# A second, channel-major load of x in place of TensorE's turns, and three gate banks

## What was changed

The host passes x a second time, with channels on the partitions (`xt`), and both layouts are loaded, each in three slots. TensorE no longer turns x; ScalarE makes the whole first half, its rounded high part and the second half straight from the loaded layout, each scaled by the gain. VectorE's low part reads the loaded layout too, and stands ahead of logit 1. The two banks of the turns are freed: one becomes a third gate bank (steps 0 to 6), the other keeps the small turned rows. The columns for the statistics stand on both sides of the weights, and each batch multiplies only those it needs. VectorE's variance has one operation fewer, `bg1` enters its bank by a copy of ScalarE, and the order of the last batch differs: tanh ahead of the last square, the variance ahead of the combination, one scaled tile on VectorE.

```diff
-WARM_UP, WARM_UP_SQUARES, WARM_UP_POWER = 26, 14, 20
+WARM_UP, FILL_V, FILL_A, WARM_UP_SQUARES, WARM_UP_POWER = 24, 3, 4, 14, 20
...
-        x_sb = sb("x_sb", [P, SLOTS + 1, TILES, D])
+        x_sb = sb("x_sb", [P, X_SLOTS, TILES, D])
+        xt_sb = sb("xt_sb", [P, X_SLOTS, KB, TOKENS])
...
-        turn, h_bank, e_bank = bank[0:2], bank[2:4], bank[4:8]
-        lhs_bank = turn[1][:, 0:P]
+        spare, e_bank = bank[0], bank[4:8]
+        h_bank = [bank[2], bank[3], spare]
+        lhs_bank = bank[1][:, 0:P]
         gain_bank = [e_bank[2], e_bank[3]]
         def e_pair(b, u, j):
-            return (turn[0], e_bank[2])[j] if b == BATCH - 1 else e_bank[2 * u + j]
+            return (spare, e_bank[2])[j] if b == BATCH - 1 else e_bank[2 * u + j]
+        def h_at(n):
+            return n % len(h_bank) if n < (BATCH - 1) * TILES else (n + 1) % 2
+        def h_last(n):
+            return max((m for m in range(n) if h_at(m) == h_at(n)), default=-1)
...
+        def gate_cols(b):
+            return slice(b - b % 2, W_END) if b < SIDE else slice(W_AT, W_END + 2 + (b - SIDE + 1) // 2 * 2)
...
+            sp.dma_start(xt_sb[:, 0], xt_v[0]).then_inc(xt_loaded[0], 16)
+            sp.dma_start(wg_a[:].rearrange("p k e -> p (k e)"), wga).then_inc(s_wga, 16)
+            sp.dma_start(wg_x[:, :, W_AT:W_END], wgx.rearrange("p (k e) -> p k e", k=KB)).then_inc(s_wgx, 16)
+            sp.dma_start(wg2_sb[:], wg2.to_broadcast([P, D])).then_inc(s_wg2, 16)
+            sp.dma_start(xt_sb[:, 1], xt_v[1]).then_inc(xt_loaded[1], 16)
             sp.dma_start(x_sb[:, 0], x_v[0]).then_inc(x_loaded[0], 16)
-            sp.dma_start(wg_a[:].rearrange("p k e -> p (k e)"), wga).then_inc(s_wga, 16)
-            sp.dma_start(wg_x[:, :, 0:D], wgx.rearrange("p (k e) -> p k e", k=KB)).then_inc(s_wgx, 16)
-            sp.dma_start(wg2_sb[:], wg2.to_broadcast([P, D])).then_inc(s_wg2, 16)
+            sp.wait_ge(xt_loaded[0], 16)
             sp.dma_start(x_sb[:, 1], x_v[1]).then_inc(x_loaded[1], 16)
-            sp.wait_ge(x_loaded[0], 16)
-            sp.dma_start(x_sb[:, SLOTS], x_v[SLOTS]).then_inc(x_loaded[0], 16)
             sp.wait_ge(gain_rows_ready, 1)
             sp.dma_start(rows_dram, gain_rows[HALF:BATCH]).then_inc(gain_rows_stored, 16)
+            sp.dma_start(xt_sb[:, 2], xt_v[2]).then_inc(xt_loaded[2], 16)
+            sp.dma_start(x_sb[:, 2], x_v[2]).then_inc(x_loaded[2], 16)
             def step(s, u):
                 if s == 2:
                     sp.wait_ge(gain_rows_stored, 16)
                     sp.dma_start(xg_gain[:, HALF:BATCH], rows_dram.unsqueeze(0).to_broadcast([P, BATCH - HALF, D])).then_inc(late_gains_loaded, 16)
-                if later(s, 1) and has(s, -2):
-                    sp.wait_ge(xT_psum, (s + 1) * KB)
-                    sp.wait_ge(xg_ready, s + 1)
-                    sp.dma_start(x_sb[:, u], x_v[s + 2]).then_inc(x_loaded[u], 16)
+                nxt = s + 2
+                if X_SLOTS <= nxt < BATCH:
+                    sp.wait_ge(xT_ready, s)
+                    sp.wait_ge(k1_ready, max(s - 1, 0))
+                    sp.wait_ge(xT_hi_ready, max(s - 1, 0))
+                    sp.wait_ge(xT_lo_ready, max(s - 1, 0))
+                    sp.dma_start(xt_sb[:, x_slot(nxt)], xt_v[nxt]).then_inc(xt_loaded[x_slot(nxt)], 16)
+                    sp.wait_ge(xg_ready, s * XG_PIECES)
+                    sp.dma_start(x_sb[:, x_slot(nxt)], x_v[nxt]).then_inc(x_loaded[x_slot(nxt)], 16)
...
-            def scaled_x(b, u, turn_of):
-                pool.wait_ge(x_loaded[u], turn_of)
-                pool.tensor_tensor(xg[:, b], x_sb[:, x_slot(b, u)],
-                                   xg_gain[:, b:b + 1].to_broadcast([P, TILES, D]), ALU.mult).then_inc(xg_ready, 1)
+                pool.memset(lhs[:, u, MU_ROWS:L_ROWS], 1.0).then_inc(cleared, 1)
+            def scaled_x(b):
+                pool.wait_ge(x_loaded[x_slot(b)], nth_load(b))
+                step_of = TILES // XG_PIECES
+                for i in range(0, TILES, step_of):
+                    at = slice(i, i + step_of)
+                    pool.tensor_tensor(xg[:, b, at], x_sb[:, x_slot(b), at],
+                                       xg_gain[:, b:b + 1].to_broadcast([P, step_of, D]), ALU.mult).then_inc(xg_ready, 1)
...
-            def evacuate(b, k, to):
-                act.wait_ge(xT_psum, b * KB + k + 1)
-                nc.scalar.activation(to, turn[k][:], ACT.Copy, scale=gain[:, k, b:b + 1]).then_inc(xT_ready, 1)
+            def scaled(b, k, to):
+                return nc.scalar.activation(to, xt_sb[:, x_slot(b), k], ACT.Copy, scale=gain[:, k, b:b + 1])
+            def whole_k0(b, o):
+                act.wait_ge(xt_loaded[x_slot(b)], nth_load(b))
+                if b >= SLOTS:
+                    act.wait_ge(e_ready, (b - 1) * PAIR)
+                scaled(b, 0, xT[:, o, 0]).then_inc(xT_ready, 1)
+            def high_k0(b, o):
+                act.wait_ge(xt_loaded[x_slot(b)], nth_load(b))
+                scaled(b, 0, xT_hi[:, o]).then_inc(xT_hi_ready, 1)
+            def whole_k1(b, o):
+                scaled(b, 1, xT[:, o, 1]).then_inc(k1_ready, 1)
             act.wait_ge(table_loaded, 1)
+            act.wait_ge(s_bg1, 2 * 16)
+            act.wait_ge(bias_bank_open, 1)
+            nc.scalar.activation(h_bank[1][:, 0:D], bg1_lanes[:], ACT.Copy).then_inc(bg1_ready, 1)
...
-            evacuate(0, 0, xT[:, 0, 0])
+            whole_k0(0, 0)
+            scaled(0, 1, xT[:, 0, 1]).then_inc(first_k1_ready, 1)
...
-                    evacuate(s + 1, 0, xT[:, o, 0])
-                    act.wait_ge(xT_ready, (s + 1) * KB)
-                    nc.scalar.activation(xT_hi[:, o], xT[:, o, 0], ACT.Copy).then_inc(xT_hi_ready, 1)
+                    high_k0(s + 1, o)
                     tile(1)
-                    evacuate(s + 1, 1, xT[:, o, 1])
+                    whole_k0(s + 1, o)
                     tile(2)
+                    whole_k1(s + 1, o)
                     square(0, s, u)
                     square(1, s, u)
                     tile(3)
...
                     square(2, LAST, o)
+                    tanh()
                     square(3, LAST, o)
-                    tanh()
                 else:
-                    scaled_last(PAIR)
                     rows_high(LAST)
                     scaled_last(PAIR + 1)
...
-            dve.wait_ge(xT_psum, KB)
-            nc.vector.tensor_scalar(xT[:, 0, 1], turn[1][:], gain[:, 1, 0:1], None, ALU.mult).then_inc(first_k1_ready, 1)
...
                 def low_part():
                     b = s + 1
                     dve.wait_ge(xT_hi_ready, b)
-                    nc.vector.scalar_tensor_tensor(xT_lo[:, o], turn[0][:], gain[:, 0, b:b + 1], xT_hi[:, o].bitcast(f32),
+                    nc.vector.scalar_tensor_tensor(xT_lo[:, o], xt_sb[:, x_slot(b), 0], gain[:, 0, b:b + 1], xT_hi[:, o].bitcast(f32),
                                                    ALU.mult, ALU.subtract).then_inc(xT_lo_ready, 1)
...
+                def scaled_last(i):
+                    dve.wait_ge(xg_ready, BATCH * XG_PIECES)
+                    dve.wait_ge(pt_ready, BATCH)
+                    nc.vector.tensor_scalar(xp[:, i - PAIR], xg[:, LAST, i], pt[:, u, i:i + 1], None, ALU.mult).then_inc(xp_ready[0], 1)
...
                     logit(0)
                     if first:
+                        low_weights()
                         x_gains(0)
                     if done:
                         combine(0)
                         combine(1)
+                    if s < LAST:
+                        low_part()
                     logit(1)
                     if s == 1:
                         bracket_rows(2)
                         bracket_rows(3)
+                    if first:
+                        x_gains(1)
                     if done:
                         combine(2)
                         combine(3)
-                    if s < LAST:
-                        low_part()
-                    if first:
-                        x_gains(1)
-                        low_weights()
                     logit(2)
                     if s == LAST:
                         rows_split(s - 1)
                 elif s == LAST + 1:
                     logit(3, LAST, o)
+                    variance()
                     combine(0)
                     combine(1)
-                    variance()
                     combine(2)
                     combine(3)
                 else:
+                    scaled_last(PAIR)
                     rows_split(LAST)
...
+            mm(h_bank[1][:, 0:D], ones_b[:], ones_b[:].unsqueeze(1).to_broadcast([P, D // P, P]), start=True, stop=True).then_inc(bias_bank_open, 1)
...
+            warm_up(FILL_V)
...
-            def turn_block(slot, k):
-                for i in range(TILES):
-                    last = mm(turn[k][:, i * P:(i + 1) * P], x_sb[:, slot, i, k * P:(k + 1) * P], ident,
```

(143 more changed lines are left out.)

90 lines of the change are left out of this document (41 added, 49 removed).

## The program it belongs to

```python
# x: (8, 512, 256); noise (cond): (8, 256); fallback_idx: (8,); D = 256
mask = (noise < 0.8); where a whole row is zero, mask[row, fallback_idx] = 1
x = x + mask[:, None, :] * x                      # each channel times 1 or 2 ("gain")
v = noise @ Wv.T + bv
attn_b = broadcast(v @ Wo.T + bo)                 # one row for each batch
h1 = gelu(concat([x, attn_b], -1) @ Wg1.T + bg1)
g = sigmoid(h1 @ Wg2.T + bg2)                     # one number for each token
fused = g * attn_b + (1.0 - g) * x
out = x + layernorm(fused) * gamma + beta
```

## The kernel as it stood

| what | value |
|---|---|
| median of 2 runs | 75.17 us (73.28 and 77.07) |
| profiled execution, its own time | 72.3 us |
| span of the profile | 70.5 us |
| TensorE matmul, busy | 63.6 us (90%) |
| VectorE, busy | 49.9 us (71%) |
| ScalarE, busy | 50.5 us (72%) |
| GpSimd, busy | 38.6 us (55%) |
| DMA | 10.38 MB, mean 147 GB/s |
| granted TensorE clock, mean | 0.994 |
| TensorE's share of the chain that ended last | 76% |

### One profiled run, no edit

The page is one execution under the profiler, slowest core; times in us unless marked ns, Lnnn a source line. Parts: engine busy times, 40 slices in busy tenths (PEclk is TensorE's granted clock), DMA queues, the critical chain, the costliest instruction groups (busy, mean ns, idle before and its releaser), DMA issues.

```text
span 70.5 us, 1543 instructions
## 1 busy us (share of the span) xinstructions
PE 63.6 (90%) x459; PEld 57.3 (81%) x459; DVE 49.9 (71%) x206; ACT 50.5 (72%) x175; POOL 38.6 (55%) x78
## 2 busy tenths in 40 slices
PE   4997999998998999999999999999999999947900
PEld 4996879996976999999999999999999978835600
DVE  0065386599979389969968996996898798692420
ACT  0834051979995999899899989989999937912330
POOL 7300000079969928965992996598399564037000
PEclk9999999999999999999999999999999999999997
DMA  0999692000029435077064415807002400733125
GB/s 1 285 278 365 238 403 100 2 9 0 0 56 376 167 84 218 28 279 267 30 249 158 188 65 232 291 12 288 19 0 102 195 9 0 297 119 128 51 105 193
DMA packets 3890, 10.38 MB, mean 147 GB/s; under 512 B 549, under 2 KB 1066, under 8 KB 3882
## 3 DMA queue, kind: packets, MB, share of 16 engines
q1 hardware_dynamic: 3592, 10.01, 38.4%
q10 hardware_dynamic: 290, 0.28, 1.2%
HBM read 6.09 MB, written 4.20 MB: 146 GB/s over the span
## 4 chain that ended last, share of the span: by engine, by line
PE 76%; DVE 7%; ACT 6%; issue 3%; POOL 3%; POOLq 0%; DVEq 0%
PE bank L800 34%; PE bank L823 8%; PE bank L730 8%; PE bank L850 5%; PE bank L807 5%; PE bank L689 4%; PE bank L701 2%; DVE xg_gain L564 2%; PE bank L842 2%; DVE junk_v L551 2%; PE bank L714 2%; DVE wg_lo L569 2%; PE bank L857 2%; POOL rs L319 1%; ACT bank L395 1%
## 5 line engine op out<-in xcount | busy, mean ns | idle before, releaser
L306 POOL TENSOR_TENSOR xg<-x_sb,xg_gain 128x1024 f32<-128x1024 f32 x8 | 19.1, 2396 | 12.1 <-DVE xg_gain L564 12.1
L800 PE MATMUL bank<-wg_x,xT 128*128 128x266 f32 x72 | 21.8, 393 | 0.5 <-DVE z L551 0.4
L551 DVE CUSTOM_DVE_ANT_0 junk_v<-bank,wg_sb 128x256 f32<-128x256 f32 x32 | 13.4, 420 | 5.2 <-ACT bank L395 5.1
L401 ACT ACTIVATE junk_a<-bank,stat 128x256 f32<-128x256 f32 x32 | 14.9, 469 | 0.8 <-PE bank L823 0.8
L800 PE MATMUL bank<-wg_hi,xT_hi 128*128 128x266 f32 x28 | 13.5, 482 | 0.0
L584 DVE SCALAR_TENSOR_TENSOR xg<-xg,pt,bank 128x256 f32<-128x256 f32 x30 | 13.0, 476 | 0.6 <-PE bank L850 0.6
L800 PEld LDWEIGHTS bank<-wg_x,xT 128*128 128x128 f32 x72 | 11.3, 191 | 1.8 <-DVE z L551 1.1
L376 ACT ACTIVATE xT<-bank,gain 128x512 f32<-128x512 f32 x15 | 10.3, 685 | 2.8 <-PE bank L730 2.8
L395 ACT ACTIVATE bank<-bank 128x256 f32<-128x256 f32 x32 | 12.2, 382 | 0.0
L319 POOL TENSOR_TENSOR rs<-ve,minus_half 128x4 f32<-128x4 f32 x8 | 8.3, 1038 | 6.4 <-DVE ve L622 6.4
L394 ACT ACTIVATE stat<-bank 128x9 f32<-128x9 f32 x32 | 5.6, 176 | 6.1 <-PE bank L807 6.0
(11 more groups left out here) (101 smaller groups left out, 104.4 us busy)
## 6 DMA issues: line engine op xcount, KB each, us to landing
x_sb<-in_x SPq DMA_DIRECT2D x8, 512.0 KB, 3.8
out<-xg SPq DMA_DIRECT2D x6, 512.0 KB, 2.6
out<-xg SPq DMA_DIRECT2D x3, 256.0 KB, 2.0
xg_gain<-late_gain_rows SPq DMA_DIRECT2D x1, 512.0 KB, 4.7
wv_sb<-in_wv SPq DMA_DIRECT2D x1, 256.0 KB, 2.8
wo_sb<-in_wo SPq DMA_DIRECT2D x1, 256.0 KB, 3.1
wg_a<-in_wga SPq DMA_DIRECT2D x1, 256.0 KB, 5.0
wg_x<-in_wgx SPq DMA_DIRECT2D x1, 256.0 KB, 5.2
```

Of the source, the lines that this page charges most:

```text
L306: pool.tensor_tensor(xg[:, b], x_sb[:, x_slot(b, u)], xg_gain[:, b:b + 1].to_broadcast([P, TILES, D]), ALU.mult).then_inc(xg_ready, 1)
L401: nc.scalar.activation(junk_a[:, u, i], e_pair(b, u, i // 2)[:, (i % 2) * D:(i % 2 + 1) * D], ACT.Square, bias=stat[:, u, i, BATCH:BATCH + ...
L551: nc.vector.tensor_tensor_reduce(junk_v[:, i], h_bank[i % 2][:, 0:D], wg2_sb[:], 1.0, 0.0, ALU.mult, ALU.add, accum_out=z[:, u, i:i + 1]). ...
L800: mm(h_bank[i % 2][:, 0:GATE_COLS], x1, w, start=(n == 0), stop=False)
```

## Expected

TensorE set the pace at 6.08 us a batch, ScalarE next at about 5.7; steady batches, start and tail sum to 5.2 us of the 70.5 us span, taking 75.17 us to 69.8 us, between 66.9 and 72.8.

## Measured

Run time went down by 3.7%.

The kernel after takes 70.83 us (median of 11 runs, 69.54 to 71.73); the kernel before, timed beside it, 72.54 us. The ratio is 0.963 (95% interval 0.957 to 0.969), so the change makes the kernel 3.7% faster. The two medians lie only 2.4% apart, since nine of the eleven runs of the kernel after had a mean granted clock of 0.975 and took about 1.4 us longer (typically 70.9 against 69.5 us); the ratio leaves most of them out. The profiled execution took 69.44 us, its span fell from 70.5 to 67.7 us.

What follows compares the result with a forecast made beforehand.

Steps and rivals of the forecast that it cites:

- TensorE would need only about 5.1 us a batch: Steady batches: without two turns of x of 0.44 us each and with fewer gate columns, TensorE falls from 6.08 us.
- ScalarE would be next, with batches of 5.7 us: Steady batches: ScalarE, occupied 5.83 us, saves 0.15 us on copies; only about 0.4 of TensorE's 0.95 us shows.
- five steady batches would give 2.0 us: Steady stretch: about 0.4 us saved per batch, over five batches, gives 2.0 us.
- GpSimd stays below: Steady batches: GpSimd, busy 55%, stays below the pace of about 5.7 us a batch, as does VectorE, busy 71%.
- the start would give 2.3 to 2.8 us: Start of the kernel: 0.8 us from the first turns, plus 1.5 to 2 us from earlier low weights and a third bank.
- Its first term: Start: the first turns of x, 0.87 us on the chain of waits, go; 0.8 us expected.
- The second: Later in the start: low weights, 1.12 us ahead of a logit, move earlier, with a third bank; 1.5 to 2 us expected.
- the last batch and the tail would give 0.6 us: End of the kernel: tanh ahead of a square and a scaled copy moved to VectorE give some 0.6 us.
- The strongest way to the other side: Low part's two SBUF operands beside GpSimd's products, and doubled x traffic, stretch batches to 6.4 us, about 77 us; slower 0.03.

## Review

### Why the direction was right and the size half of what was forecast

The main cause of the 3.7% is that TensorE no longer turns x, together with the third gate bank made of a bank that the turns had used. Before, TensorE was busy without a gap for 6.09 us a batch, 0.88 us of it in the turns; after, a batch takes 5.76 us. With turns of the same cost put back at the same places, results unused and all else of the change kept, the batch took 6.16 us. With the turns gone but only two gate banks, it took 6.02 us. So in the steady stretch neither is worth much without the other. Of the 2.8 us that the span lost, five steady batches hold 1.33 us, the start 0.75 us, the last batch and the tail 0.72 us. The kernel with the turns put back was 1.5% slower than before the change, in part by a slower start; the one with two gate banks was 2.1% faster.

That the time of 69.8 us came within 1.0 us of the measured 70.83 us is partly luck. The forecast took 5.2 us off 75.17 us, the median of two runs, while ten runs gave 72.54 us. The base was 2.6 us too high and the saving 2.4 us too large, and the two errors nearly cancel: from 72.54 us the same sum gives 67.3 us. In shares, about 7% was forecast and 3.7% came.

**That TensorE would need only about 5.1 us a batch: nearly right, by an indirect reading.** Its matmul records cover 5.70 of the 5.76 us, but they overlap; turns of 0.88 us put back lengthened the batch by only 0.40 us, so about 0.48 us of it was slack and the need some 5.3 us.

**That ScalarE would be next, with batches of 5.7 us: the length was right, with a reason that was partly wrong.** The forecast took ScalarE's occupied time, 5.83 us, and made it shorter because copies from SBUF looked cheaper (632 ns) than those from a bank (685 ns). They are not: 712 and 732 ns. ScalarE's occupied time still fell from 5.83 to 5.55 us. Of these 0.28 us, 0.12 us is that nothing waits for a whole copy any more (the next instruction follows a copy after 0.60 us; the rounded high part followed its source after 0.72 us); the rest is spread over its small operations and squares, and no run shows why. ScalarE waits 0.21 us of a batch, as it waited 0.25 us before. No run took work from ScalarE, so that it alone sets the pace is not shown. That the third gate bank is needed for this was not in the forecast's sum for a batch: with two banks it took 6.02 us.

**That five steady batches would give 2.0 us: mis-sized, they gave 1.33 us.** Four of them took 5.76 us; the first took 6.08 us, as long as before the change.

**That GpSimd stays below: right, though the profile's chain of waits points to it.** That chain puts 44% of the span on GpSimd after the change, and in each steady batch GpSimd is busy for 5.20 of 5.76 us. With half of its product left out the batch stayed at 5.76 us. Another ring of the same length must exist. In the trace it runs from ScalarE's tile 1 through its squares, VectorE's variance, logits, low part and combinations, TensorE's turns back, a gate and the brackets to the next tile 1 but one, two batches long; this was read from the timeline and not tested by itself.

**That the start would give 2.3 to 2.8 us: this is the step that failed; it gave 0.75 us.** Its first term, 0.8 us for the first turns, came out: the first gate starts at 9.35 in place of 10.09 us, 0.74 us earlier. The second, 1.5 to 2 us for the earlier low weights and the third bank, came to nothing: the whole start gained no more than the first term, and with only two gate banks the second tanh offset on GpSimd comes at 24.61 us, with three at 24.60 us. TensorE did run ahead: the gates of the second batch start at 15.53 us in place of 17.66 us. But its turns back then waited 3.2 us, until 21.63 us, for four row copies of VectorE, two of which stand behind the variance, the low part and two logits. And the variance was held: its operation `cc`, 0.16 us long elsewhere, took 1.24 us, until GpSimd's first two products ended at 18.78 us. The forecast followed the chain of the kernel before and didn't ask what would bind once that chain was shorter; GpSimd's products had ended at 19.48 us before the change, a wait of the same kind (`cb` took 0.85 us there) just behind it. With the row copies ahead of the variance the kernel was 5.6% faster than before the change, with half of GpSimd's product left out 6.4%, with both 7.3%. Together they shorten the way from GpSimd's first product to its second tanh offset by 2.20 us, more than the 1.6 to 2.1 us by which the start fell short. The half product leaves work out, so it shows where the time goes and is no gain to be had.

**That the last batch and the tail would give 0.6 us: right in sum (0.72 us), in another place.** The last interval between batches gave 0.69 us, the reordered tail 0.03 us.

The strongest way to the other side, a collision of VectorE and GpSimd over SBUF, was there in every steady batch: a small product on GpSimd (`pt`) took 0.65 in place of 0.20 us, the variance's first operation on VectorE (`cb`) 0.43 in place of 0.17 us. The second cost nothing there: with half of GpSimd's product left out `cb` was back at 0.17 us, and the batch stayed at 5.76 us. At the start such a wait did cost, as the variance held until 18.78 us shows. By the Trainium skill's page "SBUF — State Buffer", section "Who interferes with whom", a VectorE instruction with two SBUF inputs contends with a GpSimd instruction that reads SBUF, over a shared port pair that the page calls an exclusive lock. The trace agrees: `cc`, begun at 17.55 us while GpSimd's products ran, ended at 18.79 us with them, and `cb`, `cc` and the low part each read two SBUF tiles, while VectorE's combination, which reads one tile from SBUF and one from a bank, kept its 0.476 us beside GpSimd's product.

### What to carry to other kernels

When the busiest engine loses work, the gain in a steady stretch is the distance to the next ring of waits, here 0.33 us where the forecast removed 0.95 us of work, and in this case the second engine's idle time in one period gave it fairly well. The work removed may not be enough by itself: here it took a third bank as well. The start needs its own account: list what each later wait would be if the present chain were gone, above all small operations queued behind others on VectorE. When the chain of waits moves to another engine, halve that engine's work before believing it; the chain can name one of several rings of nearly equal length, as it did here. And take the time that a saving is subtracted from out of enough runs: here two runs put it 2.6 us too high.

### What the runs showed of the hardware that was not expected

- A VectorE operation of 128x4 elements can take 1.24 us instead of 0.16 us, and one of 128x16 elements 2.72 us instead of 0.38 us, when GpSimd is at work in SBUF. In the second case GpSimd was only writing zeros (eight pieces, 3.76 us), and VectorE waited for the last of them; with the same zeroing in the kernel with the half product alone the same operation took 0.38 us. Both times it began 1.1 us after the zeroing (3.77 and 3.80 against 2.70 us), so what decides between the two is not shown.
- It goes both ways: a GpSimd product of 128x4 elements took 0.65 us instead of 0.20 us behind a VectorE operation with two SBUF inputs.
- A scaled copy of 128x512 f32 on ScalarE took 712 ns from SBUF and 685 ns from a bank. Its length in the trace is not its cost in a row of copies: the next instruction started after 0.60 us.
- After TensorE was busy for 1.11 us of a stretch of 3 us, its granted clock fell to 0.50 for 2 us although it was busy all the while, and four turns took 1.06 instead of 0.60 us.
